# Dividing the attention contexts beside repeated sums, with alignment by transfers instead of transposes

### What is the reference?

```python
    qp = jax.nn.relu(jnp.einsum('bhtd,hdm->bhtm', q_ch, proj))
    kp = jax.nn.relu(jnp.einsum('bhtd,hdm->bhtm', k_ch, proj))
    ...
    aw = jnp.einsum('bhtm,bhsm->bhts', qp, kp) * mask
    ctx_intra = jnp.einsum('bhts,bhsd->bhtd', aw, v_ch)
    norm_intra = aw.sum(-1)
    out = (ctx_hist + ctx_intra) / (norm_hist + norm_intra + DELTA)[..., None]
    ...
    return out @ Wout.T + bout
```

### What does the change do?

The padding of the value tile now holds eight columns of ones for each head, so that the context matmul puts eight equal sums on partitions beside the eight channels. `DELTA` is added by ScalarE with the copy out of PSUM. After it, 16 transfers for each tile (`place`) gather the sums in `den` and the contexts in `ctxv`, both with the same order of partitions; VectorE takes the reciprocal of `den` in four pieces of 128 columns (two after the masks of the third step, two after those of the fourth) and multiplies once. The twelve transposes of a tile and their copy on ScalarE are gone. SyncE issues `place(i - 1)` between the second and the third group of the next tile's stack. The projections of q and k of tile i+1 now both stand in tile i. The attention's first norm, projections and values are moved into the last two bodies of the perturbed stage, some preparations on GpSimd into the clean stage. (`ctx_guess` is defined and not called.)

```diff
-    VROW = 2 * (2 * HG * VW + VW // 2)
+    VROW = 2 * (2 * HG * VW + D)
...
-                    row = (g // 2) * 2 * HG * D + (2 * j + g % 2) * D
+                    row = j * VW + g * D
...
-            def stack(i, first):
-
-                sp.wait_ge(qk_low_ready, 2 * (i + 1))
+            def stack(i, g, first=False):
+                if g == 0:
+
+                    sp.wait_ge(qk_low_ready, 2 * (i + 1))
+                if not first:
+
+                    sp.wait_ge(feat_psum, 2 * PAIRS * (i - 1) + 4 * (g + 1))
+                for c in range(COPIES):
+                    sp.dma_start(qk_stack[c * HG * D:(c + 1) * HG * D, :, g, :].bitcast(F32),
+                                 qk_part[c % 2][g * HG * D:(g + 1) * HG * D, :, :].bitcast(F32)).then_inc(stacked[g], 16)
+
+            half = VW // 2
+
+            def place(i):
+
+                sp.wait_ge(ctxT_ready, SETS * (i + 1))
+                for o in range(SETS):
+                    for j in range(HG):
+                        at, win = j * VW + o * half, j * VW
+                        sp.dma_start(den[at:at + half, :], ctxT[o][win + half:win + VW, :]).then_inc(placed, 16)
+                        sp.dma_start(ctxv[at:at + half, :], ctxT[o][win:win + half, :]).then_inc(placed, 16)
+
+            for g in range(GROUPS):
+                stack(0, g, True)
+
+            def tile_moves(i, first=False):
                 for g in range(GROUPS):
-                    if not first:
-
-                        sp.wait_ge(feat_psum, 2 * PAIRS * (i - 1) + 4 * (g + 1))
-                    for c in range(COPIES):
-                        sp.dma_start(qk_stack[c * HG * D:(c + 1) * HG * D, :, g, :].bitcast(F32),
-                                     qk_part[c % 2][g * HG * D:(g + 1) * HG * D, :, :].bitcast(F32)).then_inc(stacked[g], 16)
-
-            stack(0, True)
-            with sp.Fori(1, NT) as i:
-                stack(i, False)
+                    stack(i + 1, g)
+                    if g == 1 and not first:
+                        place(i - 1)
+
+            tile_moves(0, first=True)
+            with sp.Fori(1, NT - 1) as i:
+                tile_moves(i)
+            place(NT - 2)
+            place(NT - 1)
...
-            def ctx_copy(i, o):
+            def ctx_copy(i, o, first=False):
                 act.wait_ge(aw_used, GROUPS * i + 2 * (o + 1))
-                nc.scalar.copy(ctxT[o][:, :], C_BANK[:, :]).then_inc(ctxT_ready, 1)
-
-            def ctxn_copy(i, src=JOB_BANK):
-                act.wait_ge(ctxnT_psum, i + 1)
-                nc.scalar.copy(ctxnT[:, :], src[:, :]).then_inc(ctxnT_ready, 1)
-
-            def attn_body(i, first=False, before_last=False, last=False):
+                if not first:
+                    act.wait_ge(placed, 16 * PLACES * i)
+                if not first and o == 1:
+                    act.wait_ge(ctxn_ready, i)
+                nc.scalar.activation(ctxT[o][:, :], C_BANK[:, :], ACT.Identity,
+                                     bias=delta_col[:, 0:1]).then_inc(ctxT_ready, 1)
+
+            def attn_body(i, first=False, second=False, last=False):
                 for g in range(GROUPS):
-                    if g == 0 and first:
-                        xnT_copy(NT + 1, JOB_BANK)
-                    if g == 2 and not last:
+                    if g == 3 and not last:
                         xnT_copy(i + NT + 2, JOB_BANK)
-                    if g == 3 and not first:
-                        ctxn_copy(i - 1)
                     if g < 3:
                         features(i, g + 1, first)
                     elif not last:
                         features(i + 1, 0, False)
-                    if first and g < 2:
-                        qk_high(1, g)
-                    elif g == 0 and not last:
-                        qk_high(i + 1, 1)
-                    elif g == 3 and not (before_last or last):
-                        qk_high(i + 2, 0)
+                    if g < 2 and not last:
+                        qk_high(i + 1, g)
                     cross_copied(i, g, first)
                     if g == 0 and not first:
-                        ctx_copy(i - 1, 1)
+                        ctx_copy(i - 1, 1, second)
                     if g == 2:
-                        ctx_copy(i, 0)
+                        ctx_copy(i, 0, first)
...
-                nc.gpsimd.memset(ones.rearrange("p r (h w) -> p r h w", w=VW)[:, :, :, D:D + 1], 1.0).then_inc(const_step, 1)
+                nc.gpsimd.memset(ones.rearrange("p r (h w) -> p r h w", w=VW)[:, :, :, VW // 2:VW // 2 + D], 1.0).then_inc(const_step, 1)
...
+            def powers(t):
+                nc.gpsimd.tensor_tensor(ez_all[:, bass.ds(t * SUB, SUB), :], two[:, :, :],
+                                        z_all[:, bass.ds(t * SUB, SUB), :], ALU.pow).then_inc(ez_ready, 1)
+
+            with pool.Fori(0, 7) as i:
+                powers(i)
             rstd_pow(NT)
+            with pool.Fori(7, NT) as i:
+                powers(i)
             rstd_pow(NT + 1)
...
-            def ctx_normalised(i, o, nth, first=False):
-                dve.wait_ge(ctok_psum, SETS * i + nth + 1)
-                if nth == 0 and not first:
-                    dve.wait_ge(ctxnT_psum, i)
-                raw = X_BANK[:, :].rearrange("p (s h w) -> p s h w", s=SUB, h=2 * HG)
-                step = Steps(dve, norm_ctx_step, 2 * (SETS * i + nth))
-                step(V.tensor_scalar(den[:, :, :], raw[:, :, :, D], DELTA, None, ALU.add))
-                step(V.reciprocal(rden[:, :, :], den[:, :, :]))
-                part = ctxn[:, :, o * 2 * HG * D:(o + 1) * 2 * HG * D].rearrange("p s (h d) -> p s h d", d=D)
-                V.tensor_tensor(part, raw[:, :, :, 0:D], rden[:, :, :].unsqueeze(3).to_broadcast([P, SUB, 2 * HG, D]),
-                                ALU.mult).then_inc(ctxn_ready, 1)
-
-            def attn_finished(i, tile, src=JOB_BANK):
+            def ctx_guess(i, first=False):
+
+                dve.wait_ge(placed, 16 * PLACES * (i + 1))
+                if not first:
+                    dve.wait_ge(ctxn_ready, i)
+                V.tensor_scalar(rden[:, :].bitcast(I32), den[:, :].bitcast(I32), 0x7FFFFFFF, None,
+                                ALU.bitwise_xor).then_inc(guess_step, 1)
+                dve.wait_ge(guess_step, i + 1)
+                V.tensor_scalar(rden[:, :], rden[:, :], GUESS, None, ALU.mult).then_inc(guess_ready, 1)
+
+            def ctx_reciprocal(i, parts):
+                dve.wait_ge(placed, 16 * PLACES * (i + 1))
+                for k in parts:
+                    V.reciprocal(rden[:, k * P:(k + 1) * P], den[:, k * P:(k + 1) * P]).then_inc(den_step, 1)
+
+            def ctx_multiplied(i, n, first=False):
+                dve.wait_ge(den_step, n)
+                if not first:
+                    dve.wait_ge(attn_psum, i)
+                V.tensor_tensor(ctxnT[:, :], ctxv[:, :], rden[:, :], ALU.mult).then_inc(ctxn_ready, 1)
+
+            def attn_finished(i, tile, src=X_BANK):
...
-                    if g == 0:
-                        if first:
-                            split_xnT(NT + 1)
-                            qk_low(1, 0)
-                        elif not second:
-                            attn_finished(i - 2, i - 2)
-                        if not (first or last):
-                            qk_low(i + 1, 1)
-                    if g == 1:
+                    if g < 2 and not last:
+                        qk_low(i + 1, g)
+                    if g == 2:
                         if not last:
                             values(i + 1, 1 - par)
-                        if first:
-                            qk_low(1, 1)
+                        if not (first or second):
+                            attn_finished(i - 2, i - 2)
+                    if g == 3 and not last:
+                        if before_last:
+                            split_xnT(i + NT + 2)
                         else:
-                            ctx_normalised(i - 1, 1, 0, second)
-                    if g == 2:
-                        if not last:
-                            split_xnT(i + NT + 2)
-                        if not first:
-                            ctx_normalised(i - 1, 0, 1)
-                    if g == 3 and not (before_last or last):
-                        qk_low(i + 2, 0)
+                            split_xnT(i + NT + 2, anTh, anTl)
                     diag_masked(i, g, first)
                     if g == 0 and not last:
                         stats(i + NT + 2, following)
                     if g == 1 and not last:
                         dve.wait_ge(xnT_psum, i + NT + 2)
                         normalise(i + NT + 2, following)
-                    if g == 3 and last:
-                        ctx_normalised(i, 0, 0)
+                    if g == 2 and not first:
+                        ctx_reciprocal(i - 1, (0, 1))
+                    if g == 3 and not first:
+                        ctx_reciprocal(i - 1, (2, 3))
```

(224 more changed lines are left out.)

108 lines of the change are left out of this document (42 added, 66 removed).

### What did one profiled run look like?

The page is one execution under the profiler, slowest core; times in us unless marked ns, Lnnn a source line. Parts: engine busy times, 40 slices in busy tenths (PEclk is TensorE's granted clock), DMA queues, the critical chain, the costliest instruction groups (busy, mean ns, idle before and its releaser), DMA issues.

```text
span 967.7 us, 25461 instructions
## 1 busy us (share of the span) xinstructions
PE 922.6 (95%) x8566; PEld 655.3 (68%) x8566; DVE 604.5 (62%) x2004; ACT 523.8 (54%) x981; POOL 342.0 (35%) x406
## 2 busy tenths in 40 slices
PE   2999999999978899999999999999999999999998
PEld 1556656566646688888788888878886666666664
DVE  6888888655665466666676666666654454455444
ACT  2566666455445465656556565556554555455453
POOL 7334335999811010111111010111103645654654
PEclk9999999999999999999999999999999999999999
DMA  8000000000014423344443422344400000000000
GB/s 216 19 0 0 0 0 1 0 0 0 0 35 100 99 57 69 83 87 87 87 87 65 85 64 63 70 87 87 89 2 1 22 22 11 22 22 11 22 22 22
DMA packets 41568, 43.85 MB, mean 45 GB/s; under 512 B 6976, under 2 KB 24896, under 8 KB 41536
## 3 DMA queue, kind: packets, MB, share of 16 engines
q1 hardware_dynamic: 39520, 42.95, 19.9%
q10 hardware_dynamic: 2016, 0.47, 0.3%
HBM read 5.58 MB, written 4.19 MB: 10 GB/s over the span
## 4 chain that ended last, share of the span: by engine, by line
PE 87%; DVE 7%; issue 2%; POOL 1%; SPq 1%; ACT 1%; DMA 1%; DVEq 0%; ACTq 0%; POOLq 0%
PE bank L1297 11%; PE bank L1208 11%; PE bank L1088 7%; PE bank L1089 7%; PE bank L1090 7%; PE bank L1121 6%; PE bank L1280 6%; PE bank L1162 5%; PE bank L1330 5%; PE bank L1308 4%; DVE aw L919 3%; PE bank L1083 3%; PE bank L1333 2%; DVE xn L769 2%; PE bank L1262 2%; PE bank L1096 2%
## 5 line engine op out<-in xcount | busy, mean ns | idle before, releaser
L591 POOL TENSOR_TENSOR var_eps<-mean_var,eps_tile 128x4 f32<-128x4 f32 x49 | 10.0, 205 | 496.8 <-DVE mean_var L720 496.8
L919 DVE TENSOR_TENSOR aw<-bank,causal 128x512 f32<-128x512 f32 x256 | 158.6, 682 | 9.0 <-PE bank L1297 8.2
L1297 PE MATMUL bank<-qf,kf 64*128 64x128 f32 x2048 | 132.8, 280 | 0.0
L1297 PEld LDWEIGHTS bank<-qf,kf 64*128 64x128 f32 x2048 | 120.5, 189 | 17.4 <-issue 10.4
L474 ACT COPY aw<-bank 128x512 f32<-128x512 f32 x128 | 68.7, 589 | 104.6 <-PE bank L1308 104.6
L466 ACT ACTIVATE qf<-bank 128x512 f32<-128x512 f32 x128 | 77.6, 606 | 48.4 <-PE bank L1280 48.4
L943 DVE SCALAR_TENSOR_TENSOR qk_low<-bank,bqk_sb,qk_high 128x512 fp32r<-128x512 f32 x32 | 24.0, 750 | 101.8 <-ACT qk_high L482 101.8
L657 POOL TENSOR_TENSOR ez_all<-two,z_all 128x32 f32 x16 | 86.8, 5452 | 1.0 <-DVE z_all L848 1.0
L607 POOL TENSOR_TENSOR ez<-two,z 128x32 f32<-128x32 f32 x16 | 86.9, 5429 | 0.4 <-DVE z L900 0.4
L1280 PE MATMUL bank<-qk_stack,proj_parts 128*128 128x512 f32 x256 | 76.5, 421 | 8.9 <-DVE aw L919 4.5
L1088 PE MATMUL bank<-xnTh,w1h_perturbed 128*128 128x512 f32 x128 | 84.3, 659 | 0.7 <-issue 0.7
(11 more groups left out here) (184 smaller groups left out, 1894.6 us busy)
## 6 DMA issues: line engine op xcount, KB each, us to landing
qk_stack<-qk_high SPq DMA_DIRECT2D x128, 128.0 KB, 2.4
qk_stack<-qk_low SPq DMA_DIRECT2D x128, 128.0 KB, 2.4
out_x<-x_all SPq DMA_DIRECT2D x16, 256.0 KB, 2.3
x_all<-in_L_attn_x SPq DMA_DIRECT2D x7, 512.0 KB, 7.1
w_clean<-in_L_ffn_W SPq DMA_DIRECT2D x2, 256.0 KB, 3.7
x_all<-in_L_attn_x SPq DMA_DIRECT2D x2, 256.0 KB, 6.1
abs_b_row<-in_L_ffn_b ACTq DMA_DIRECT2D x1, 256.0 KB, 4.2
proj_copies<-in_L_attn_proj SPq DMA_DIRECT2D x16, 8.0 KB
```

The costliest lines, as they stand in the source:

```text
L919: V.tensor_tensor(blocks, DIAG_BANK[b][e][:, :].rearrange("p (y k t) -> p y k t", y=2, k=2), causal[:, :].unsqueeze(1).unsqueeze(1).to_bro ...
L1297: last = mm(DIAG_BANK[b][e][:, at:at + P], k[rows, cols], q[rows, cols], start=True, stop=True)
```

### How fast was the old version?

| what | value |
|---|---|
| median of 3 runs (lowest to highest) | 969.81 us (966.95 to 970.82) |
| the profiled execution, its own time and its span | 969.58 us, 967.7 us |
| busy: TensorE, VectorE, ScalarE, GpSimd | 922.6 us (95%), 604.5 us (62%), 523.8 us (54%), 342.0 us (35%) |
| chain that ended last | TensorE 87%, VectorE 7%, issue 2% |
| attention stage from 400 to 720 us | TensorE busy about 98% of it |
| one `qk_stack` transfer, median from issue to landing | 2.4 us |
| 32 diagonal score matmuls in a row at full granted clock | 2.06 us |

### Faster or slower?

New time over old: 1.1233, so slower.

The change made the kernel slower: 1088.96 us (median) against 968.38 us before, a ratio of 1.1233 with a 95% interval of 1.1183 to 1.1282. Of the four executions after the change one was in a slow state, at 5071.99 us, and is left out of the ratio; the other three took 1085.29 to 1089.06 us. The profiled execution took 1089.06 us, with a span of 1087.3 us against 967.7 us.

What follows compares the result with a forecast made beforehand. The prediction took the transfer queue to bind each attention tile: 969.8 + 105 for the tile period + 21 for the clock - 15 for entry and undisturbed tiles + 5 at the end, about 1086 us; given as 1083, range 1040 to 1120.

Steps and rivals of the forecast that it cites:

- The path behind the landing: Attention, last placement to next tile: context copy, norm copy and relus (3.6 us), cross scores and contexts (3.2), 6.8 us.
- The period: Attention tile: late placements lengthen it to 34.6 us, 7.5 more than now, in 14 tiles: +105 us, before the clock.
- The clock: Attention: TensorE's score matmuls run slower after it idles; 1.5 us added per tile, +21 us.
- the transposes: Attention: twelve fewer per tile, four costing 0.60 us, so about 1.9 us a tile if nothing else binds.
- the mis-sized term: Savings claimed for the merged entry, about 12 us, two undisturbed tiles, 3, and removed transposes, about 1.9 us a tile.
- the merged entry: Start of attention, its first work moved into the stages before: gives back about 12 us.
- two undisturbed tiles: Attention: two tiles not delayed by placements give back 3 us.
- The end: Final stage after attention: the last tile's placements cost it about 5 us.
- The other side: Attention: small transfers issue much faster, placements land before they are wanted; near 935 us; faster by over 0.5% given 0.06.

Runs made afterwards that it cites:

- the kernel with a free queue: Against the changed kernel: placements ahead of the next tile's stack, and the eight context placements issued by GpSimd instead of SyncE; 961.37 us, or 961.1 without reciprocals.

### Why was the prediction right, and where its terms were off?

**The cause.** The kernel became 120 us slower because SyncE issues transfers one by one, at about 0.63 us each, and the change put 16 more of them behind eight others at the moment when two engines wait for the last. The 16 of one tile were issued from 511.48 to 521.5 us and the last had landed at 522.9; ScalarE had then been idle for 7.7 us, VectorE for 8.1 and TensorE, behind ScalarE, for 7.1. Putting the same 16 transfers ahead of the stack's first group, and nothing else, brought 1089 us down to 974.34. Leaving out eight of them brought 1003.92. This is shown, not argued. It is issue that costs, not bytes: while the placements moved, the transfer engines were busy for one or two tenths of the time, over the whole tile for 32%, and the kernel at 974 us moves the same bytes.

The Trainium skill, "DMA: Bandwidth & Descriptors", section "Issuing engines are not separate DMA queues", says that issuing on several engines only saves the sequencer's time to start a transfer, "which is usually small relative to the DMA itself". The first half agrees with the runs: with the placements ahead of the stack and eight of the 16 issued by GpSimd, the kernel took 961.37 us instead of 974.34. The second half does not hold here: one issue took 0.63 us, a third of the 1.9 us from there to the landing, and while landings overlap, issues do not. Eight stack transfers and 16 placements took 15.3 us to issue (506.20 to 521.5), and the last had landed 1.4 us behind that.

**The path behind the landing.** The prediction named ScalarE's context copy and norm copy, the relus, the cross scores and the contexts as the way to the next tile, not VectorE's division. Mostly that was right: with the reciprocals left out the kernel took 1086.03 us. (The four had been bounded at 1.41 us each; they took 0.90.) The trace has a context copy at 522.90, the norm copy at 523.49, scores at 524.12 and the next tile's features at 531.21. One link differs: the relus were done at 526.0, and the cross scores began only at 527.69, when TensorE came out of 3.79 us of diagonal scores. At the lower clock the way led over these and not over the relus.

**The period.** Forecast were 10.2 us from the tile's first features to the first stack transfer, 17.6 from there to the last landing and 6.8 to the next tile, and 1.5 for a lower clock: 36.1 in all. The tile shown has 10.9 (its first step took 6.8 us and not 6.1), 16.7 and 8.3 with the clock in it, 35.9; the mean over 11 tiles is 35.35, against 27.08 before. Over 14 tiles the forecast was +126 us. From the start of the second tile to the start of the last there are 497.3 us after (317.26 to 814.55) and 380.0 before (325.10 to 705.07): +117.3.

**The clock.** TensorE idled for 7.1 us, then 32 score matmuls took 3.79 us (2.06 at the full clock) and 16 cross scores 1.92 (1.06): the granted clock was at the lower of its two levels, 1.2 GHz, and back at 2.4 GHz by the next tile. In the windows of a tile the mean granted clock is 0.86 to 0.90. With half of the placements left out TensorE's wait shrank to 2.0 us in one tile, its clock stayed at the upper level, and the same way from the landing to the next features took 5.7 us instead of 8.3. So this way was priced at 6.8 us and takes 5.7, and the clock was priced at 1.5 us a tile and costs 2.6. Two errors of 1.1 us cancel; that their sum was met is luck.

**What the entry and the transposes give back, the mis-sized term.** Forecast were 12 us for the merged entry and 3 for two undisturbed tiles; the second attention tile starts at 317.26 us instead of 325.10, which is 7.8. The first features come earlier (284.97 instead of 289.25 us), but a wait in the first tile was kept: ScalarE may not overwrite q and k before all 16 transfers of the first stack have read them, and TensorE stands for 4.60 us behind it, at 297.44. The transposes were priced at the 0.60 us that a group of four is busy. Their neighbours start 0.53, 0.53 and 0.41 us after them, because the next instruction overlaps the tail of the last; and the period of the kernel with a free queue, with or without reciprocals, was 26.1 us against 27.08, with TensorE busy for 25.56 us of it against 26.63. They are worth 1.0 us a tile.

**The end.** Forecast were 5 us, for the last tile's placements. From the start of the last tile to the end of the span the kernel lost 10.1 us (272.7 against 262.6), and the placements are not all of it. From the last features to the end there are 250.5 us before, 261.1 after, and still 256.0 with the placements ahead of the stack. In both of these kernels with placements TensorE waits 3.5 us for the last tile but one to be added to `x`, which VectorE does behind a softmax step for which it had waited 4.6 us on GpSimd, and 1.9 us for the last tile's division, which VectorE does behind a cast that waits for TensorE. The kernel before has neither wait, and with half of the placements or all reciprocals left out both stay as long, to 0.1 us. So the transfers do not cause them; the rows point to the order in which the change puts the last tiles' work, which no run took back. How the remaining 5 us divide, between placements, reciprocals (4.6 us less at the end without them) and the granted clock (0.92 and 0.90 over the two stretches of 30 us behind the last features, 1.00 with the placements ahead), no run separates.

**The sum.** Forecast were 126 - 12 - 3 + 5 = 116 us, which makes 1086, given as 1083 within 1040 to 1120; measured in the spans are 117.3 - 7.8 + 10.1 = 119.6. The mechanism was right, but that the sum is so close is luck in part: the tiles cost 8.7 us less than priced, the entry and the undisturbed tiles gave back 7.2 less (the last of them is counted with the end), and the end cost 5.1 more.

**The other side.** The strongest way to a faster kernel was named as placements that land in time, near 935 us (969.8 less 30 for the transposes and 12 for the entry is 928, or 933 with the 5 of the end). With the order of issue mended and two engines issuing, it was 961.37 us, 0.8% below before. The mechanism was the right one and its price too high: about 15 us for the transposes (16 x 0.96) and not 30, 7.8 for the entry and not 12, and a loss of 13.6 us at the end that was not counted.

### What carries over to other kernels?

Count transfers as work of the engine that issues them: number times issue time, and in the order in which they stand, against the moment when each is wanted. When a step is moved from a compute engine to transfers, draw up that queue for one period first; a queue that is not full can still be late: here SyncE issued for 20 of 35 us (32 issues at 0.63), and two engines waited 8 us for it. And price instructions that are taken out of a full pipeline by the distance between starts, not by the length of their rows.

### What was not expected of the hardware?

- Four transposes in a row are busy for 0.60 us and move what follows by only 0.41 to 0.53 us.
- A reciprocal of 128 columns took 896 ns on VectorE and one of 32 took 353: 5.7 ns for each further column, (896 - 353) / 96, so one over 32 columns is not a fair quarter of it.
- GpSimd issued the same transfers in 487 ns each (eight in 3.91 us), not slower than SyncE's 589 (starts 0.63 us apart), and they landed 2.0 us after issue, SyncE's 1.9.
